# Routing work of a Mamba and mixture-of-experts kernel moved from VectorE to ScalarE and GpSimd

## The diff under test

The marks of units 6 to 11 are made by ScalarE (sixteen `Abs` of 128x32 and one `Relu` of 128x512 a unit) in place of one comparison on VectorE. The first difference of units 1 to 8 is taken by GpSimd, from a copy in SBUF that now has 96 rows in place of 32. The row numbers of parts 0 and 1 are picked by GpSimd, with one multiplication and five halving additions for each two picks, in place of VectorE's multiplication and reduction.

```diff
-            csb = msb("csb", [2 * NS, UT])
+            csb = msb("csb", [96, UT])
...
+            def rest_on_pool(f):
+                return 0 < f <= ROUTE_AT[0]
...
-                        pe.wait_ge(s_r1, f + 1)
+                        pe.wait_ge(*((s_cev, f + 1) if rest_on_pool(f) else (s_r1, f + 1)))
...
# ScalarE
                 def mark(b):
-                    if not has(b) or PART_OF[b] > 0:
-                        return
-                    act.wait_ge(s_away, b + 1)
-                    act.activation(away, away, ACT.Abs).then_inc(s_abs, 1)
+                    if not has(b) or PART_OF[b] == NPART - 1:
+                        return
+                    q = PART_OF[b]
+                    at = (b - PARTS[q][0]) * TPU
+                    if q == 0:
+                        act.wait_ge(s_away, b + 1)
+                        act.activation(away, away, ACT.Abs).then_inc(s_abs, 1)
+                    else:
+                        act.wait_ge(s_keep, 2 * (b + 1))
+                        act.wait_ge(s_oh, b)
+                        act.wait_ge(s_idx, q)
+                        for k in range(TOPK):
+                            for j in range(TPU):
+                                t = act.activation(away[:, k, :, j], ief[:], ACT.Abs, scale=-1.0,
+                                                   bias=I8F[:, b * TPU + j, k:k + 1])
+                        t.then_inc(s_abs, 1)
                     act.wait_ge(s_abs, b + 1)
-                    act.activation(picked[:, :, :, b * TPU:(b + 1) * TPU], away, ACT.Relu,
+                    act.activation(picked[:, :, :, at:at + TPU], away, ACT.Relu,
                                    scale=-1.0, bias=1.0).then_inc(s_oh, 1)
...
                     if f > 0:
                         act.wait_ge(s_cst, 16 * f)
-                    act.activation(csb[:], PA[0:2 * NS, :], ACT.Copy).then_inc(s_cev, 1)
+                        act.wait_ge(s_r1, f)
+                    act.activation(csb[:], PA[0:96, :], ACT.Copy).then_inc(s_cev, 1)
...
# GpSimd
+                def first_rest(f):
+                    if not has(f) or not rest_on_pool(f):
+                        return
+                    pool.wait_ge(s_hi, f + 1)
+                    pool.wait_ge(s_cev, f + 1)
+                    pool.wait_ge(s_mid, f)
+                    pool.wait_ge(s_bcs, f)
+                    pool.tensor_tensor(r1[:], csb[:], bcs[:, f % 2, :], ALU.subtract).then_inc(s_r1, 1)
...
+                def halving(ins):
+                    halved[0] += 1
+                    ins.then_inc(s_pl2, 1)
+                    pool.wait_ge(s_pl2, halved[0])
+
+                def route_picks(q):
...
+                    pool.wait_ge(s_pos, q + 1)
+                    for pair in range(2):
+                        ks = slice(pair * 2, pair * 2 + 2)
+                        halving(pool.tensor_tensor(prod[:, :, :, 0:T], picked[:, ks, :, 0:T],
+                                                   place[:, :, 0:T].unsqueeze(1).to_broadcast([P, 2, NE, T]), ALU.mult))
+                        e = NE // 2
+                        while e > 1:
+                            halving(pool.tensor_tensor(prod[:, :, 0:e, 0:T], prod[:, :, 0:e, 0:T], prod[:, :, e:2 * e, 0:T],
+                                                       ALU.add))
+                            e //= 2
+                        halving(pool.tensor_tensor(idxf[:, ks, 0:T], prod[:, :, 0, 0:T], prod[:, :, 1, 0:T], ALU.add))
+                    pool.tensor_copy(lists, idxf[:, :, 0:T]).then_inc(s_idx, 1)
+
                 def part_routed(v):
                     if v == PARTS[PART_OF[v]][0]:
+                        if PART_OF[v] < NPART - 1:
+                            route_picks(PART_OF[v])
                         pool.wait_ge(s_idx, PART_OF[v] + 1)
...
# GpSimd's body: between the products of pairs 3 and 4
                     scatter_some(u, 3)
+                    first_rest(u + 1)
                     times_c(u, 4)
...
# VectorE
                 def first_rest(f):
-                    if not has(f):
+                    if not has(f) or rest_on_pool(f):
                         return
...
                 def route_counts(q):
                     dve.wait_ge(s_pt, q + 1)
+                    if q > 0:
+                        dve.wait_ge(s_idx, q)
...
                     route_places(q)
-                    route_picks(q, 0)
-                    route_picks(q, 1)
-                    route_rows(q)
...
                     gate(u - 1, 1)
-                    mark_unit(u - 3)
                     for k in range(5, ROUTE_CHUNK):
```

More of the change, by code:

```diff
@@ L340, in mamba_moe_kernel @@
             s_pt, s_pr, s_v, s_incl, s_pos, s_te, s_idx = (msem(n) for n in ("s_pt", "s_pr", "s_v", "s_incl", "s_pos", "s_te", "s_idx"))
+            s_pl2 = msem("s_pl2")
             s_xg = [msem(f"s_xg{i}") for i in range(NX)]
@@ L1516, in away_from @@
                     pool.tensor_tensor(away, experts_of(TPU), picks_of(0, b, b + 1), ALU.subtract).then_inc(s_away, 1)
+                halved = [0]
+                def halving(ins):
[3 more added lines that the diff above has]
+                def route_picks(q):
+                    first, n = PARTS[q]
+                    T = n * TPU
+                    idxf = incl[:].rearrange("p e j -> p (e j)")[:, 0:TOPK * MAXT].rearrange("p (k j) -> p k j", k=TOPK)
+                    lists = IDX[:, first * NL:(first + n) * NL].rearrange("p (j k) -> p k j", k=TOPK)
+                    pool.wait_ge(s_pos, q + 1)
[10 more added lines that the diff above has]
+                    pool.tensor_copy(lists, idxf[:, :, 0:T]).then_inc(s_idx, 1)
                 def part_routed(v):
                     if v == PARTS[PART_OF[v]][0]:
+                        if PART_OF[v] < NPART - 1:
+                            route_picks(PART_OF[v])
                         pool.wait_ge(s_idx, PART_OF[v] + 1)
@@ L1690, in mark @@
                                              picks_of(first, begin, end), ALU.is_equal)
[L1692 to L1695, removed]
                 def route_views(q):
```

## What the kernel has to compute

```python
def _L0_attn_ref(x, W_in, w_conv, b_conv, W_x, W_dt, b_dt, A_log, D, W_out):
    xz = x @ W_in.T
    x_inner, z = jnp.split(xz, 2, axis=-1)
    x_conv = silu(_depthwise_causal_conv(x_inner, w_conv, b_conv))
    x_dbl = x_conv @ W_x.T
    delta, Bm, Cm = jnp.split(x_dbl, [D_INNER, D_INNER + D_STATE], axis=-1)
    delta = jax.nn.softplus(delta @ W_dt.T + b_dt)
    A = -jnp.exp(A_log.astype(jnp.float32))
    y = _selective_scan(x_conv, delta, Bm, Cm, A, D)
    y = y * silu(z)
    return y @ W_out.T

def _L0_ffn_ref(x, router_w, router_bias, gate_w, up_w, down_w, ...):
    logits = flat.astype(jnp.float32) @ router_w.T + router_bias
    scores = jax.nn.softmax(logits, axis=-1)
    topk_scores, topk_idx = jax.lax.top_k(scores, TOPK)
    ...
```

## Baseline

| what | value |
|---|---|
| median of 3 runs | 1574.79 us (1574.57 to 1575.15) |
| the profiled execution, its own time | 1572.66 us |
| its span in the trace | 1570.7 us |
| granted TensorE clock, mean | 0.975 of full |
| PE busy | 1398.1 us (89%) |
| VectorE (DVE) busy | 1313.8 us (84%) |
| GpSimd (POOL) busy | 1170.0 us (74%) |
| ScalarE (ACT) busy | 971.2 us (62%) |
| VectorE busy, 400 to 500 us / 850 to 900 us | 99.00 of 100 / 49.30 of 50 us |
| GpSimd busy, same windows | 72.83 / 45.67 us |

### One profiled run, no edit

One profiled execution on the slowest core, in us unless ns is written; L12 is line 12 of the kernel. 1 busy time (PEld: TensorE's weight loads), 2 busy tenths in 40 slices (PEclk: granted clock), 3 DMA queues, 4 the chain that ended last, 5 costly groups with the idle time before them and its releaser, 6 DMA issues.

```text
span 1570.7 us, 20128 instructions
## 1 busy us (share of the span) xinstructions
PE 1398.1 (89%) x5560; PEld 807.8 (51%) x5560; DVE 1313.8 (84%) x1702; ACT 971.2 (62%) x2138; POOL 1170.0 (74%) x743
## 2 busy tenths in 40 slices
PE   5988999999999699888988968788999999999996
PEld 2334444444444244333433423257889889976664
DVE  7999999999999999999999999963743456556767
ACT  5658779779778476775875936556454444433455
POOL 1567677777777399998998958987677767777774
PEclk9999999999999899999999988999999999999998
DMA  6322433333333224242322212386767767742332
GB/s 206 108 79 110 142 102 128 124 120 119 115 133 112 84 93 154 93 166 73 120 88 102 93 64 90 105 307 177 216 192 206 197 191 200 199 110 79 108 100 86
DMA packets 172793, 207.80 MB, mean 132 GB/s; under 512 B 17682, under 2 KB 137234, under 8 KB 163730
## 3 DMA queue, kind: packets, MB, share of 16 engines
q1 hardware_dynamic: 154290, 169.28, 33.6%
q0 software_dynamic: 16384, 33.59, 7.2%
q10 hardware_dynamic: 2016, 3.67, 0.8%
HBM read 129.40 MB, written 77.07 MB: 131 GB/s over the span
## 4 chain that ended last, share of the span: by engine, by line
PE 39%; issue 19%; POOL 17%; DVE 15%; ACT 9%; SPq 1%; DVEq 0%; DMA 0%; ACTq 0%; POOLq 0%
POOL ARENA L1489 9%; DVE RB L1620 6%; POOL xs_scratch L394 6%; PE RB L1009 6%; PE Y L804 5%; PE RB L1033 4%; PE PAB L1009 4%; PE RB L984 3%; ACT ARENA L1271 3%; DVE ARENA L1626 3%; PE PAB L735 3%; PE Y L1022 2%; PE Y L998 2%; PE RB L968 2%; PE RB L970 2%
## 5 line engine op out<-in xcount | busy, mean ns | idle before, releaser
L1489 POOL TENSOR_TENSOR ARENA<-ARENA 128x2048 f32<-128x2048 f32 x127 | 575.8, 4533 | 155.9 <-DVE ARENA L1626 154.6
L1626 DVE TENSOR_TENSOR_SCAN ARENA<-ARENA,RB 128x1024 f32<-128x1024 f32 x256 | 585.4, 2287 | 10.7 <-DVE RB L1620 2.1
L804 PE MATMUL Y<-ARENA,idf 128*128 128x512 f32 x1024 | 492.8, 604 | 5.8 <-POOL ARENA L1489 5.4
L1271 ACT ACTIVATE ARENA<-dl,Aneg 128x510 f32<-128x510 f32 x512 | 336.4, 710 | 140.8 <-DVE ARENA L1626 139.7
L1567 POOL DMA_INDIRECT rows<-ys_scratch,IDX x256 | 244.5, 955 | 91.2 <-issue 81.6
L1620 DVE TENSOR_TENSOR RB<-xc,RB 128x1024 f32<-128x1024 f32 x256 | 309.9, 1211 | 0.1
L804 PEld LDWEIGHTS Y<-ARENA,idf 128*128 128x128 f32 x1024 | 194.2, 193 | 185.1 <-issue 146.9
L785 PE MATMUL RB<-bcs,selb 96*128 96x512 bf16 x512 | 157.7, 390 | 101.2 <-DVE ARENA L1626 93.7
L394 POOL DMA_INDIRECT xs_scratch<-stage,IDX x144 | 145.1, 1007 | 67.2 <-issue 34.6
L785 PEld LDWEIGHTS RB<-bcs,selb 96*128 96x128 bf16 x512 | 42.5, 99 | 263.2 <-DVE ARENA L1626 166.8
L394 POOL DMA_INDIRECT xs_scratch<-hsb,IDX x112 | 111.7, 997 | 37.7 <-issue 33.5
(11 more groups left out here) (187 smaller groups left out, 2080.6 us busy)
## 6 DMA issues: line engine op xcount, KB each, us to landing
ARENA<-c_scratch SPq DMA_DIRECT2D x64, 1024.0 KB, 4.7
xs_scratch<-zrow SPq DMA_DIRECT2D x88, 256.0 KB, 6.5
xg<-xs_scratch SPq DMA_DIRECT2D x88, 256.0 KB
ys_scratch<-yo SPq DMA_DIRECT2D x88, 256.0 KB
xn_scratch<-xn SPq DMA_DIRECT2D x16, 256.0 KB, 2.4
xn2T_scratch<-xn2T SPq DMA_DIRECT2D x16, 256.0 KB
ARENA<-in_gate_upT SPq DMA_DIRECT2D x4, 1024.0 KB, 10.3
rows<-ys_scratch,IDX POOLq DMA_INDIRECT x256, 2.5
```

Source lines behind the costliest of these rows:

```text
L804: t = pe.matmul(Y[h][:], idf[:], state[k % H_RING][:, i * UT:(i + 1) * UT], start=False, stop=p == NPAIR - 1 and i == NP2 - 1)
L1271: t = act.activation(a[:, i, :, 1:SEQ], dl[:, u % 2, h, :, 1:SEQ], ACT.Exp, scale=Aneg[:, h, n:n + 1])
L1489: pool.tensor_tensor(state_pair[p % (H_RING // NH)], state_pair[p % (H_RING // NH)], Cq[n % CQ_RING][:, at_c:at_c + CW].unsqueeze(1).to_br ...
L1626: dve.tensor_tensor_scan(state[k % H_RING], decay[k % A_RING], RB[k % 2][:], 0.0, ALU.mult, ALU.add).then_inc(s_scan, 1)
```

## On the chip

Change in run time: -1.3%.

The kernel after takes 1554.09 us (median of 4 runs, 1553.35 to 1554.81) against 1574.68 us before, a ratio of 0.9871 with a 95% interval of 0.9854 to 0.9888: 20.6 us faster, where 13 were forecast.

What follows compares the result with a forecast made beforehand. VectorE was taken to bound units 0 to 7, with GpSimd level from unit 9 on. First differences 5, marks 6, picks 3 gained and 1 lost made 13 us: 1562 us, in a range of 1550 to 1576.

Steps and rivals of the forecast that it cites:

- VectorE sets the pace of units 0 to 7, and the eight first differences are worth about 5 us: Units 0 to 7: VectorE loses 0.66 us in each of eight units on its path, about 5 us gained.
- From unit 9 on GpSimd stands level with VectorE and is the floor: From 640 to 926 us the chain of waits runs through GpSimd's products with C and its row scatters.
- VectorE's 99%: Scan units: VectorE is busy about 99% of every 50 us window, read as setting the pace of units 0 to 7.
- 28 us of marks on VectorE's account: Marks, 4.7 us in each of six units: they look like 28 us, but GpSimd can't follow.
- Only GpSimd's 7.9 us of idle can come out with the marks, say 6: GpSimd idles 7.9 us ahead of its products over 340 us; about 6 gained if ScalarE's marks don't hold up decays.
- Each mark is 4.7 us of VectorE's time: Marks in six units: VectorE loses 4.7 us in each by the profile's rows.
- Two parts' picks cost GpSimd 17 us each, 1 us lost in unit 8 and 3 gained in unit 14: Picks moved to GpSimd: about 17 us estimated from its product's rate; next product in unit 8 near 552 instead of 550.9.
- the reason given for unit 14: Unit 14: without marks VectorE is ahead, GpSimd picks at once, no longer waits for chunks behind the route; 3 us gained.
- VectorE's 23 us of picks: Picks of two parts: 11.5 us of VectorE's work for each, moved to GpSimd, which waits for them anyway.

## Looking back

### Why the prediction was right in direction and short in size

The forecast was 1562 us, 13 us faster; measured were 1554.09 us, 20.6 us faster. The main cause is the marks, the 128x512 comparisons that make one-hot rows, one a unit: on VectorE each waited for GpSimd's running product (its multiplication of two chunks by C, 4.5 us), and GpSimd's next product then waited for VectorE, 2 us in each of six units. Moving the marks alone from VectorE to ScalarE took 12.3 us out, and bringing only them back to VectorE in the changed kernel put 14.3 us on.

*VectorE sets the pace of units 0 to 7, and the eight first differences are worth about 5 us.* Right: those units shrank by 4.7 us (478.36 to 473.64 us from the first product to the third of unit 8), and GpSimd had room for its 1.2 us each. Two kernels that differ only in these differences show the same step, 478.35 and 473.64 us.

*From unit 9 on GpSimd stands level with VectorE and is the floor.* Right as to the floor. From 570 to 910 us of the kernel before, GpSimd was busy for 312.0 us, in which the profile does count its scatters (87.8 us); 20.1 us of issue ahead of the scatters aren't counted, and with the 7.9 us of idle ahead of the products that makes the whole 340. VectorE's 99% was not all its own work, as the step on the 4.7 us below shows. After the change units take 61.03 us, GpSimd idles 1.1 us ahead of its products in 340 us, and with one scatter of sixteen left out (1.3 us of GpSimd) the units fell by 1.2 us to 59.9. That GpSimd was the floor is why 28 us of marks on VectorE's account gave only 12.

*Only GpSimd's 7.9 us of idle can come out with the marks, say 6.* This is the step that failed, in its size: 12.0 us came out of that stretch, 2 us in each of six units. Two things were missing from the sum. The idle was counted in a window that holds five of the six marks, and rounded down, where 1.4 us six times is 8.4. And GpSimd's scatter behind the mark was itself 0.64 us longer (1.65 against 1.01 us), time that the profile books as busy and the forecast took for GpSimd's own work; six times that is 3.8. Together 12.2, against 12.0 measured.

*Each mark is 4.7 us of VectorE's time.* As a price of the row it was right, as a reading it wasn't: the operation takes 1.06 us where it runs undisturbed, 4.40 us with a quarter of its elements beside a product of GpSimd, and 1.03 to 5.78 us in a single execution with the same code, by whether it met a product. The mark reads two operands from SBUF; the chunk products, which read one of theirs from PSUM, stay at 1.21 us beside any product of GpSimd. The Trainium skill, SBUF — State Buffer, section "SBUF: two separate sides", says that VectorE and GpSimd share a pair of SBUF ports under an exclusive lock, that an operation of VectorE with two SBUF inputs takes it against a GpSimd operation that reads SBUF, and that whichever starts first gets the pair while the other "fully blocks". By that rule the mark would wait for the product that runs already, and the trace agrees, with 3.7 us. On who comes first it differs: three marks, two with only the picks moved and one with only the marks brought back, stand in the traces as begun 0.35 to 0.41 us ahead of a product and still ended 0.92 us behind it. That the scatter's 0.64 us are the same lock, held by the mark, is likely, as the scatter takes its row numbers from SBUF, but no run shows it apart.

The wait closed a circle. The mark could end only 0.9 us behind GpSimd's product, the chunk behind the mark needed 3.5 us more, and GpSimd's next product needed that chunk: 4.5 us from product to product, while its two scatters fill only 2.5. In the kernel before, all six marks met a product in this way. ScalarE has no part in this: its marks take 4.15 us a unit and held up nothing that the time shows.

*Two parts' picks cost GpSimd 17 us each, 1 us lost in unit 8 and 3 gained in unit 14.* About right in the sum: they took 15.7 us, gained 0.1 us in unit 8 and 2.2 in unit 14. But the reason given for unit 14, that GpSimd would pick at once, didn't hold: it waited 2.90 us for VectorE's half of the route, where a subtraction of 0.18 us took 5.09 us beside a product. That it would no longer wait for the chunks behind the route did hold: 4.96 us of that wait before, none after. Nor are the 2.2 us all the picks' own. The marks moved alone gained 1.2 us there and the picks moved alone 0.9, and with the whole change less one scatter of sixteen this stretch took 27.00 us, 0.9 less than before. VectorE's 23 us of picks were indeed time for which GpSimd had waited: moved alone, in an execution in which every mark met a product, they brought 0.8 us over the whole scan.

Up to the first product 0.6 us were lost, and behind the scan 0.7 gained. All stretches together make the 19.2 us by which the span shrank; the medians differ by 20.6, as the profiled executions are not the median ones.

### What to carry to other kernels

Two engines that look busy 99% and 92%, as VectorE and GpSimd did here from 570 to 910 us, can be holding each other up: where an operation is several times longer than the same form elsewhere, compare its end with the ends of the other engine's operations, and look for the circle of waits that it closes. Price a move from such a row by the distance between the waiting engine's operations before and without it, not by the row's busy time, and add the other engine's lengthened operations to its idle time. A quarter of the work in the same place is a cheap test of whether a row's time is its own.

### What the runs showed of the hardware that was not expected

A 128x512 comparison on VectorE with two SBUF inputs took 1.03 to 1.07 us where GpSimd ran no product, 4.6 to 4.9 us if it began 0.5 to 0.8 us behind the start of a 4.53 us product, and 5.8 to 5.9 us in the three cases in which it stands as begun 0.35 to 0.41 us ahead of one. A 128x128 comparison took 4.3 to 4.4 us beside a product. An indirect DMA issued by GpSimd during a 3.01 us comparison took 2.94 us in place of 0.96. VectorE's first step of a chunk, which reads one operand from PSUM, took 1.21 to 1.22 us inside a product and 1.21 to 1.25 us outside. Even the route's smallest steps were caught: in unit 14 after the change a 128x32 subtraction with two SBUF inputs, 0.18 us in the two other parts, took 5.09 us: it stands as begun 0.5 us ahead of a product of GpSimd (905.95 to 910.45 us) and ended 0.06 us behind it. Nor does it take two inputs: in unit 14 of the kernel before, a `TENSOR_SCALAR` of 128x32 from f32 to int32, with one tensor read, took 2.91 us and ended 0.05 us behind a product (926.76 against 926.71 us), and 0.18 us in the expert groups.

VectorE's timeline of the kernel after:

```profile
905.15 0.36 DVE L1776 TENSOR_TENSOR prod<-ends,gf 128x192 f32<-128x192 f32 x1
905.42 5.09 DVE L1778 TENSOR_TENSOR base<-ends,cntf 128x32 f32<-128x32 f32 x1
910.55 0.35 DVE L1779 TENSOR_REDUCE tef<-prod 128x6 f32<-128x192 f32 x1
```

GpSimd's first step of the picks behind it, which waited for the rest of VectorE's route:

```profile
913.36 3.11 POOL L1562 TENSOR_TENSOR prod<-picked,place 128x1536 f32<-128x1536 bf16 x1 [2.90 <-DVE place L1793]
```

The `TENSOR_SCALAR` of the kernel before:

```profile
923.85 2.91 DVE L1717 TENSOR_SCALAR cnti<-incl 128x32 int32<-128x32 f32 x1
```

On GpSimd, five halving additions and the multiplication ahead of them took 7.6 us for 1536 elements in 48 sums, against 5.7 us for VectorE's multiplication (1.76 us) and reduction (3.97 us) before.
